# Tile products among the last group's, early weighted one-hots, and gathered chunks that trail by eight batches

## The edit

The edge weights of pass 2 are split into their parts at the start of pass 1, into a buffer of their own instead of a piece of H3, and the one-hots of the first two weighted batches are made in pass 1, ahead of its last tiles. The products with W1 and W2 of the 21 tiles that do not need the last group are placed among the last group's products; the last four tiles follow. In pass 0 VectorE's split of the first piece of the new features stands before those four tiles. In pass 2 the gathered chunks start eight batches (VLAG = 2 steps of four) after the dense ones, in 28 steps in place of 30, still 7 chunks a step. Only the 1200 weights that are used are transposed, and some small tiles share another tile's memory.

```diff
@@ -69,6 +69,13 @@
     HB = 2 * BW
     ORDER = (tuple(range(NG)), (4, 5, 6, 7, 0, 1, 2, 3), tuple(range(NG)))
 
+
+
+    LATE = [sorted({d // P for d in (ORDER[q][-1] * GD, (ORDER[q][-1] + 1) * GD - 1)}) for q in range(2)]
+    LATE = [list(range(t[0], t[-1] + 1)) for t in LATE]
+    TILES = [[t for t in range(NT) if t not in late] + late for late in LATE] + [list(range(NT))]
+    EARLY = [NT - len(late) for late in LATE]
+    assert TILES[0] == TILES[2]
 
...
@@ -104,8 +111,10 @@
     VB = VD // P
     VRING = 20
     DSTEPS = ND * GB // 4
-    VT = -(-VN // DSTEPS)
-    assert V0 + DSTEPS * VT <= RSLOTS and VN >= (DSTEPS - 2) * VT
+    VLAG = 2
+    VSTEPS = DSTEPS - VLAG
+    VT = -(-VN // VSTEPS)
+    assert V0 + VSTEPS * VT <= RSLOTS and VN >= (VSTEPS - 2) * VT
     VBASE = [(V0 + n) // BLC * P + RANGE[(V0 + n) % BLC] - VD for n in range(VN)]
     VLAST = [max(n for n in range(VN) if VBASE[n] // GD <= k) for k in range(NG - ND)]
     VFIRST = [min(n for n in range(VN) if (VBASE[n] + RD - 1) // GD >= k) for k in range(NG - ND)]
...
@@ -142,7 +151,9 @@
         H3 = sb("H3", [P, NT, 3 * F], BF16)
 
         loB, keyB = sb("loB", [P, NW], BF16), sb("keyB", [P, NW], BF16)
-        ew1C = sb("ew1C", [P, NW])
+        WN = ND * GB * BW
+        ew1C = sb("ew1C", [P, WN])
+        w_part = sb("w_part", [P, 3, WN], BF16)
 
         colR = sb("colR", [P, RSLOTS, 4])
         srcC = sb("srcC", [P, RSLOTS], I32)
...
         rowstat = sb("rowstat", [P, 6])
         rowaggr = sb("rowaggr", [P, 2])
         rowsc = sb("rowsc", [P, 3])
 
-        ARENA = 79 * 1024 // 4
+        ARENA = 2 * GROUP
...
@@ -305,9 +317,6 @@
         v_eq = v_eq.rearrange("p (d j) -> p d j", j=VT)
         v_end = VRING * F + 3 * RD * VT + 2 * VRING
         v_ix = h3_words[:, v_end - 2 * VRING:v_end].bitcast(I32)
-
-        WN = ND * GB * BW
-        w_part = h3_words[:, v_end:v_end + 3 * WN // 2].bitcast(BF16).rearrange("p (k c) -> p k c", k=3)
 
         bank = [ctx.enter_context(nc.psum_tensor(f"bank{i}", [P, 512], F32))[:, :] for i in range(8)]
 
...
             def fast_onehots():
                 dve.wait_ge(s_tpf, 4 + 2 * (-(-WT // 4)))
-                chain, first = Chain(dve, s_dvesplit0), GB // 4 - 1
+                first = GB // 4 - 1
                 for b0, b1, pieces in ((0, first, (0, 1)), (first, first + 1, (2, 3)), (first + 1, first + 2, (4,)),
...
-                    split_pieces(chain, 0, pieces)
+                    split_pieces(fast_split, 0, pieces)
+
+            def weight_parts():
+
+                for k in range(2):
+                    v.tensor_copy(w_part[:, k, :], ew1C).then_inc(s_wpart, 1)
+                    dve.wait_ge(s_wpart, 2 * k + 1)
+                    v.tensor_tensor(ew1C, ew1C, w_part[:, k, :], ALU.subtract).then_inc(s_wpart, 1)
+                    dve.wait_ge(s_wpart, 2 * k + 2)
+                v.tensor_copy(w_part[:, 2, :], ew1C).then_inc(v_ready, 1)
+
+            def first_weighted_onehots():
+
+                dve.wait_ge(s_wr, 1)
+                dve.wait_ge(v_ready, 1)
+                for k in range(2):
+                    onehots_weighted(0, k)
 
             def fast_weighted_onehots():
-                dve.wait_ge(s_built, NBATCH + 4)
-                dve.wait_ge(s_wr, 1)
-                dve.wait_ge(s_pdv, 2 * NT)
-                rest = ew1C[:, 0:WN]
-                for k in range(2):
-                    v.tensor_copy(w_part[:, k, :], rest).then_inc(s_wpart, 1)
-                    dve.wait_ge(s_wpart, 2 * k + 1)
-                    v.tensor_tensor(rest, rest, w_part[:, k, :], ALU.subtract).then_inc(s_wpart, 1)
-                    dve.wait_ge(s_wpart, 2 * k + 2)
-                v.tensor_copy(w_part[:, 2, :], rest).then_inc(v_ready, 1)
-                dve.wait_ge(v_ready, 1)
 
...
-                def step(b, half):
-                    gathered_onehots(b, half)
-                    for k in range(4):
+                def dense_step(b, first=0):
+                    for k in range(first, 4):
                         onehots_weighted(b, k)
 
-                with dve.Fori(0, DSTEPS // 2) as i:
+                for b in range(VLAG):
+                    dense_step(b, 2 if b == 0 else 0)
+                with dve.Fori(0, VSTEPS // 2) as i:
                     for half in range(2):
-                        step(i * 2 + half, half)
-                if DSTEPS % 2:
-                    step(DSTEPS - 1, 0)
+                        gathered_onehots(i * 2 + half, half)
+                        dense_step(i * 2 + (half + VLAG))
+                assert VSTEPS % 2 == 0
+
+            fast_split = Chain(dve, s_dvesplit0)
+
+            def convolved(q, k0, k1):
+
+                for k in range(k0, k1):
+                    t = TILES[q][k]
+                    dve.wait_ge(s_pmm, q * NT + k + 1)
+                    v.scalar_tensor_tensor(H[:, t, :], bank[6 + k % 2][:, 0:F], innorm[:, t:t + 1], (b1b, b2b)[q],
+                                           ALU.mult, ALU.add).then_inc(s_pdv, 1)
 
             for q in range(3):
                 with dve.If(fast == 1):
                     if q == 0:
                         fast_onehots()
+                        convolved(0, 0, EARLY[0])
+                        split_pieces(fast_split, 1, (0,))
+                        convolved(0, EARLY[0], NT)
+                        split_pieces(fast_split, 1, range(1, 5))
                     if q == 1:
-                        dve.wait_ge(s_h3, 10)
+                        weight_parts()
+                        convolved(1, 0, EARLY[1])
+                        first_weighted_onehots()
+                        convolved(1, EARLY[1], NT)
                     if q == 2:
                         fast_weighted_onehots()
                 with dve.Else():
@@ -966,19 +998,17 @@
                         dve.sem_inc(s_h3, 5)
                         general_start()
                     general_onehots(q, q)
-                for t in range(NT):
-                    dve.wait_ge(s_pmm, q * NT + t + 1)
-                    ps = bank[6 + t % 2][:, 0:F]
                     if q < 2:
-                        v.scalar_tensor_tensor(H[:, t, :], ps, innorm[:, t:t + 1], (b1b, b2b)[q],
-                                               ALU.mult, ALU.add).then_inc(s_pdv, 1)
-                    else:
-                        v.tensor_tensor(xN[:, t, :], xN[:, t, :], ps, ALU.add).then_inc(s_pdv, 1)
-                        if t:
-                            dve.wait_ge(s_pdv, 2 * NT + t)
-                            v.bn_stats(stats[:, t - 1, :], xN[:, t - 1, :])
-                if q == 0:
-                    split_pieces(ch, 1, range(5))
+                        convolved(q, 0, NT)
+                    if q == 0:
+                        dve.sem_inc(s_h3, 5)
+
+            for t in range(NT):
+                dve.wait_ge(s_pmm, 2 * NT + t + 1)
+                v.tensor_tensor(xN[:, t, :], xN[:, t, :], bank[6 + t % 2][:, 0:F], ALU.add).then_inc(s_pdv, 1)
+                if t:
...
-            for to in (keyB, loB, ew1C):
-                for t0 in range(0, WT, 4):
+            for to, w_end in ((keyB, NW), (loB, NW), (ew1C, WN)):
+                for t0 in range(0, -(-w_end // P), 4):
                     n = min(4, WT - t0)
                     act.wait_ge(s_tps, u + 1)
-                    w0, w1 = t0 * P, min((t0 + n) * P, NW)
+                    w0, w1 = t0 * P, min((t0 + n) * P, w_end)
...
+            def activated(t0, t1):
+
+                for t in range(t0, t1):
+                    act.wait_ge(s_pdv, t + 1)
+                    last = a.activation(H[:, t, :], H[:, t, :], ACT.Relu, scale=onorm[:, t:t + 1])
+                    if t % TP == TP - 1:
+                        last.then_inc(s_relu, 1)
+
...
-                                if q == 2 and g * (GB // 4) + j == VLAST[k] // VT + 1:
+                                if q == 2 and g * (GB // 4) + j == VLAST[k] // VT + 1 + VLAG:
                                     take_gathered(k)
                         if g > 0:
                             take_agg(q, g - 1)
+                    if q == 0:
+                        activated(0, EARLY[0])
                     take_agg(q, groups - 1)
+                    if q == 0:
+                        for i in range(EARLY[0] // TP):
+                            first_half(i)
+                        activated(EARLY[0], NT)
+                        for i in range(EARLY[0] // TP, 5):
+                            first_half(i)
...
-                if q == 0:
-                    for t in range(NT):
-                        act.wait_ge(s_pdv, t + 1)
-                        last = a.activation(H[:, t, :], H[:, t, :], ACT.Relu, scale=onorm[:, t:t + 1])
-                        if t % TP == TP - 1:
-                            last.then_inc(s_relu, 1)
-                            first_half(t // TP)
+                    if q == 0:
+                        activated(0, NT)
+                        for i in range(5):
```

(65 more changed lines are left out.)

## The program it belongs to

```python
def layer0(feat, eweight, W1, b1, W2, b2, src, dst):          # 3125 nodes
    out_norm, in_norm = rsqrt(clip(deg_out, 1)), rsqrt(clip(deg_in, 1))
    h = segment_sum(((feat * out_norm) @ W1)[src], dst) * in_norm + b1
    h = relu(h)
    h = segment_sum(((h * out_norm) @ W2)[src], dst) * in_norm + b2
    return segment_sum(h[src] * eweight, dst)

def reference(x, src, dst, edge_type_16, edge_weight, edge_weight1, ...):
    x = x + layer0(relu(layernorm(x)), edge_weight1, W1, b1, W2, b2, src, dst)
    return x + layer1(relu(layernorm(x)), src, dst, edge_type_16, edge_weight, ...)
```

## Baseline

| | us |
|---|---|
| median of 3 runs (lowest to highest) | 1897.6 (1897.08 to 1899.52) |
| the profiled execution, by the clock of the runs | 1905.75 |
| its span in the profile | 1903.7 |
| busy: TensorE matmul, VectorE, GpSimd, ScalarE | 1502.9, 1170.6, 1123.2, 360.7 |

### Its profile

The page is one execution under the profiler, slowest core; times in us unless marked ns, Lnnn a source line. Parts: engine busy times, 40 slices in busy tenths (PEclk is TensorE's granted clock), DMA queues, the critical chain, the costliest instruction groups (busy, mean ns, idle before and its releaser), DMA issues.

```text
span 1903.7 us, 42935 instructions
## 1 busy us (share of the span) xinstructions
PE 1502.9 (79%) x16187; PEld 1113.9 (59%) x16187; DVE 1170.6 (61%) x3773; ACT 360.7 (19%) x830; POOL 1123.2 (59%) x1087
## 2 busy tenths in 40 slices
PE   3746998995888899668777888778887888878886
PEld 3633665554866677436555666556665666656654
DVE  7989995205898888534554555555555455554554
ACT  7164555000222222310010000000001000000000
POOL 1500000782777774057777777777777777777772
PEclk9977999997599999767888888887788788887887
DMA  4302200311111111023222222332222222222221
GB/s 118 99 1 95 123 2 15 152 65 50 48 47 48 47 49 28 27 82 81 79 78 79 80 78 80 80 80 80 79 79 78 80 78 80 80 79 80 80 78 35
DMA packets 65418, 133.03 MB, mean 70 GB/s; under 512 B 19891, under 2 KB 45478, under 8 KB 64055
## 3 DMA queue, kind: packets, MB, share of 16 engines
q0 software_dynamic: 47280, 99.19, 19.4%
q1 hardware_dynamic: 18052, 32.56, 4.9%
HBM read 114.44 MB, written 17.24 MB: 69 GB/s over the span
## 4 chain that ended last, share of the span: by engine, by line
PE 32%; POOL 24%; DVE 17%; issue 15%; DMA 8%; ACT 2%; DVEq 1%; POOLq 0%; SPq 0%; ACTq 0%
POOL arena L570 17%; PE bank L1640 9%; POOL H L549 7%; PE bank L1472 6%; DMA arena<-table_scratch,arena 6%; DVE oh_words L846 4%; DVE arena L1055 3%; PE bank L1660 3%; PE bank L1643 2%; PE bank L1645 2%; PE bank L1449 2%; PE bank L1476 2%; DMA H<-table_scratch,H 1%; DVE arena L698 1%; PE bank L1489 1%
## 5 line engine op out<-in xcount | busy, mean ns | idle before, releaser
L570 POOL DMA_INDIRECT arena<-table_scratch,arena x831 | 798.6, 961 | 335.0 <-issue 232.0
L1640 PE MATMUL bank<-arena 128*128 128x256 bf16 (+15 forms) x3369 | 589.7, 282 | 58.7 <-DMA arena<-table_scratch,arena 58.4
L1643 PE MATMUL bank<-arena 128*128 128x48 bf16 x2493 | 506.5, 225 | 0.0
L1640 PEld LDWEIGHTS bank<-arena 128*128 128x128 bf16 x3369 | 313.3, 110 | 141.0 <-DMA arena<-table_scratch,arena 68.2
L1030 DVE TENSOR_TENSOR arena<-arena 128x80 bf16<-128x80 bf16 (+1 forms) x342 | 86.6, 294 | 385.2 <-PE bank L1645 381.9
L1643 PEld LDWEIGHTS bank<-arena 128*128 128x128 bf16 x2493 | 278.2, 112 | 1.3
L549 POOL DMA_INDIRECT H<-table_scratch,H x196 | 211.8, 1081 | 64.9 <-issue 54.0
L1472 PE MATMUL bank<-arena,H 128*128 128x400 bf16 x1200 | 229.4, 337 | 3.0 <-DVE H L383 3.0
L1330 ACT COPY arena<-bank 128x512 f32<-128x512 f32 x98 | 59.0, 602 | 879.3 <-PE bank L1645 879.3
L1034 DVE TENSOR_SCALAR arena<-iota_h,arena 128x256 bf16<-128x256 int16 x831 | 181.5, 295 | 0.0
L1645 PE MATMUL bank<-arena 128*16 128x16 bf16 x831 | 157.1, 189 | 0.0
(11 more groups left out here) (248 smaller groups left out, 1877.1 us busy)
## 6 DMA issues: line engine op xcount, KB each, us to landing
arena<-table_scratch,arena POOLq DMA_INDIRECT x831
spill_scratch<-arena SPq DMA_DIRECT2D x4, 2500.0 KB, 7.8
arena<-spill_scratch SPq DMA_DIRECT2D x4, 2500.0 KB, 9.6
H<-table_scratch,H POOLq DMA_INDIRECT x196
table_scratch<-H SPq DMA_DIRECT2D x5, 480.0 KB, 2.9
table_scratch<-H SPq DMA_DIRECT2D x1, 1600.0 KB, 7.1
out_dram<-arena SPq DMA_DIRECT2D x24, 64.0 KB
edge_scratch<-arena SPq DMA_DIRECT2D x1, 1160.2 KB
```

The source lines that it names most:

```text
L570: g.indirect_dma_start(ring[:, n, :], None, table3, bass.IndirectOffsetOnAxis(ap=idxs[:, n:n + 1], axis=0)).then_inc(landed[n // RJ], 16)
L1640: t_.matmul(bank[q % 2][:, (a0 - q * QD) * R:(a1 - q * QD) * R], row, seg[:, (a0 - d0) * R:(a1 - d0) * R], start=False, stop=False, skip_g ...
L1643: t_.matmul(bank[2][:, 0:3 * P].rearrange("p (k d) -> p k d", d=P)[:, :, d0:d0 + RD], row, tim, start=False, stop=False, skip_group_check= ...
```

## Forecast, written ahead of the run

Gathers were taken to pace the third pass, with TensorE alone bounding its last 55 us. An earlier start (5 us) plus the lag (20) less added chunk products (4) gave 21 us, 1897.6 to 1876.5 us; range 1866 to 1887 us.

## Timing with the edit

New time over old: 0.9946, so faster.

The changed kernel took 1889.56 us (median of 5 runs, 1882.71 to 1890.39) against 1897.08 us before (1894.91 to 1899.52): a ratio over all runs of 0.9946, with a 95% interval of 0.9927 to 0.9964. The medians differ by 7.5 us, and the ratio stands for about 10 us, where 21 us were forecast. A second set of runs gave 1886.84 us against 1901.91 us, 0.9917 (0.9889 to 0.9946). The timed runs of the changed kernel lie in two clusters some 7 us apart (1882.7 to 1882.9 and 1889.6 to 1890.4), with the profiled one in the upper, and the profiled execution of before lies above all its timed runs, so that the two profiles differ by 15.4 us where the medians differ by 7.5 us; nothing here shows why.

The account below looks back on a forecast made before the run.

Parts of the forecast that it names:

- the table store, and with it the first gather, comes 5 us earlier: Start of the third pass's gathers: shorter tails of the first two passes were to bring it 5 us forward.
- the end of the first pass: First pass's tail: with 21 tile products inside the last group, about 5.5 us of tail stays and 4 us are saved.
- The end of the second pass: Second pass's tail: it shrinks likewise, but about 4 us of one-hots before the last four tiles leave 1 us.
- The lag of eight batches: Third pass: batch 106 needs chunk 172 in place of 186, so 14 gathers, 20 us, are saved.
- The added chunk products in the heavy stretch: End of the third pass: the heavy stretch also holds 14 chunks' products, about 4 us more of TensorE.
- The two early batches of one-hots: Second pass's tail: two weighted one-hots ahead of the last four tiles on VectorE, about 4 us.
- The strongest way to the other side: Third pass: TensorE cannot run eight batches ahead, the 20 us vanish, one-hots delay the store; 1902 us, no separate chance given.

## Looking back

### Why the prediction was wrong

The main cause of the small gain: the change lets VectorE run its one-hots almost without a pause, from 448.0 to 467.4 us, just when GpSimd begins to gather, and the start of the gathers is held off for 9.4 us. The sixth gather starts 25.3 us after the table's store is issued, against 15.9 us before. The gathers set the pace of the third pass: in the kernels with the lag (and without added pauses) the way from the sixth gather to the heavy stretch took 244 to 246 us, whether the gathers began early or late. So the 9.4 us are lost in full. With VectorE made to wait until five gathers had landed, nothing else changed, the sixth gather started after 15.3 us and the kernel took 1875.8 us against 1901.2 us before (0.9866), more than the 21 us that were forecast; the change itself stands at 0.9946 and, in a second set of runs, at 0.9917.

Point by point:

- The step that failed is "the table store, and with it the first gather, comes 5 us earlier". The store came 3.5 us earlier in the profile of the change and 4 to 8 us earlier in the other profiles of kernels that keep the tile products inside the last group. Of the 3.5 us the end of the first pass gave 1.4 us, where 4 us were forecast: its tail measured 7.8 us in place of 5.5 us, for TensorE waited 2.75 us there while VectorE split the first piece. The end of the second pass gave 2.1 us, where 1 us was forecast (the same 4 us, less 4 us of one-hots, would have left nothing). But the gathers did not come with the store: the copy of the first indices took 5.92 us in place of 0.38 us, the second gather 4.55 us in place of 1.17 us, and the sixth gather came 5.9 us later than before. From the profile before I had read that GpSimd waited for TensorE only 4.4 us, and took the start of the gathers to depend on the table alone.
- The lag of eight batches was sized about right. It was forecast to bring the heavy stretch (the last 14 of the 120 batches, from batch 106 on, where two groups are applied at once) 14 gathers, 20 us, closer to the start of the gathers. From the sixth gather to batch 106 it measured 245.5 us against 267.0 us: 21.5 us.
- The added chunk products in the heavy stretch were forecast at 4 us and measured 2.6 us (50.9 us against 48.3 us).
- The two early batches of one-hots did stand in front of the last tiles, from 441.15 to 445.25 us, 4.1 us as forecast; without the lag, all the other parts of the change together brought 1894.5 us against 1901.2 us, and the first copy took 0.20 us.
- The strongest way to the other side was put on TensorE failing to run eight batches ahead. TensorE did run ahead; the loss was on an engine whose work the change does not touch. The lag alone shows the trade: added to the kernel before, it brought 1901.1 us against 1901.2 us, since the first copy was then held for 14.48 us.

In the profiles the sum closes: 3.5 us from the store, 21.5 us from the lag, less 9.4 us of hold and 2.6 us of chunk products, is 13.0 us; the pass ended 13.1 us sooner. These are measured stretches, so they must add up; what they show is that the lag was there in full and that the hold took nearly half of it.

The page "SBUF — State Buffer" of the Trainium skill says, under "Who interferes with whom", that a VectorE instruction with two SBUF inputs contends with a GpSimd instruction that reads SBUF. The trace agrees for the copy: it reads SBUF, the one-hots beside it have two inputs there, and it took 5.92 us in place of 0.38 us. The same page of the Trainium skill says, under "Summary: rules for kernel authors", that the one that issues second is blocked until the first has finished. Here the block lasted over 14 instructions, and 35 with the lag alone, until VectorE paused, and the measurement decides. The same page of the Trainium skill reports that tensor_tensor, the instruction that makes the one-hots here, was not seen to stall a DMA, and infers as the reason that making descriptors needs the write side of the port. Here a gather beside such instructions took 4.55 us, and 6.64 us when the copy was moved away; but the kernel has a gather take its index from SBUF, and whether that read or the descriptors were held is not shown.

What stays open is which accesses are held. Before the change VectorE also ran without a pause, from 457.14 to 463.4 us, and the copy inside that run took 0.38 us; with VectorE held first and then running without a pause, the gathers beside it took 1.0 to 1.3 us. That the hold ends at a pause is shown by where the three held copies ended, each within 0.1 us of the end of VectorE's run. A pause put in after every batch does not add to this: the copy took 0.40 us there, but it lay between two pauses. What lets one access through and not another is not shown.

### What to carry to other kernels

A wait that a change removes may have been the quiet in which another engine did its work. Before giving VectorE an unbroken run, look at what GpSimd starts in that time, and whether that is what the stage waits for. If it is, idling VectorE at the right place can pay: here 11.5 us of it made the third pass 10.7 us shorter.

### What the runs showed of the hardware

A copy of 20 indices on GpSimd took 0.20 us beside an idle VectorE. Beside unbroken runs of VectorE instructions with two inputs it took 5.88, 5.92 and 14.48 us, and ended each time at VectorE's first pause, of about 0.1 us; beside other such runs it took 0.38 and 0.40 us. The hold seems to work the other way too, in the second pass, off the critical path: the split of the weights, now beside GpSimd's products, took 4.73 us for the first subtraction of 1200 columns, against 1.41 us where it stood alone before. No run moved it apart from the change.
